# VectorE's image warp with two product buffers, sums placed between the next products

**Profile.** How to read it: one execution, slowest core, us unless ns; L and a number is a source line. 1 busy time by engine, 2 the same in 40 slices (tenths; PEclk the granted TensorE clock), 3 DMA queues, 4 the chain that set the end, 5 groups by cost and what they waited for, 6 DMA issues and landing times.

```text
span 2140.8 us, 52085 instructions
## 1 busy us (share of the span) xinstructions
PE 1998.4 (93%) x15230; PEld 1427.3 (67%) x15230; DVE 1912.5 (89%) x6474; ACT 981.5 (46%) x2612; POOL 1018.6 (48%) x1066
## 2 busy tenths in 40 slices
PE   4559999999999999999999999999999999999996
PEld 2346667776676777667667777766776776667773
DVE  8888999899899989899999999999999999999942
ACT  2433444454444444444444445444444454445432
POOL 5324554454365536436545555565545554555201
PEclk9779999999999999999999999999999999999998
DMA  9965555665566656555655665565556555654322
GB/s 217 242 174 126 125 138 144 144 158 140 127 141 143 144 135 161 145 131 130 151 136 135 163 151 141 135 141 141 143 137 165 143 139 120 152 140 120 96 78 69
DMA packets 336149, 302.98 MB, mean 142 GB/s; under 512 B 187010, under 2 KB 255692, under 8 KB 335482
## 3 DMA queue, kind: packets, MB, share of 16 engines
q1 hardware_dynamic: 290074, 184.03, 35.2%
q0 software_dynamic: 42624, 109.35, 21.8%
q10 hardware_dynamic: 3168, 6.29, 1.0%
HBM read 273.71 MB, written 65.70 MB: 159 GB/s over the span
## 4 chain that ended last, share of the span: by engine, by line
PE 84%; DVE 10%; issue 4%; DVEq 1%; another core or an unknown queue 0%; DMA 0%; ACT 0%; SPq 0%; POOL 0%; ACTq 0%; POOLq 0%
PE bank L1374 29%; PE bank L1412 28%; PE bank L1406 5%; PE bank L1230 4%; DVE work L883 3%; PE bank L1306 3%; PE bank L1381 2%; PE bank L1349 2%; PE bank L1359 2%; PE bank L1332 2%; PE bank L1423 2%; PE bank L1390 1%; DVE work L897 1%; DVE work L901 1%; PE bank L1314 1%
## 5 line engine op out<-in xcount | busy, mean ns | idle before, releaser
L607 POOL DMA_INDIRECT work<-strips,gather_now x512 | 736.2, 1438 | 159.0 <-issue 136.4
L1374 PE MATMUL bank<-x1T,wiT 128*128 128x256 f16 x6144 | 753.6, 273 | 13.9 <-issue 13.0
L1412 PE MATMUL bank<-woT,hidden_parts 128*128 128x512 f16 x3072 | 747.4, 379 | 0.0
L1374 PEld LDWEIGHTS bank<-x1T,wiT 128*128 128x128 f16 x6144 | 597.4, 98 | 149.9 <-issue 56.3
L883 DVE TENSOR_TENSOR work<-work 128x72 f32<-128x72 f32 x4096 | 681.6, 283 | 11.7 <-issue 3.5
L1199 ACT ACTIVATE hidden<-bank 128x256 f32<-128x256 f32 x512 | 196.5, 384 | 669.9 <-PE bank L1381 365.1
L1412 PEld LDWEIGHTS bank<-woT,hidden_parts 128*128 128x128 f16 x3072 | 279.4, 98 | 242.2 <-issue 1.1
L603 POOL TENSOR_TENSOR gather_now<-group_now,no_offset 128x8 int32<-128x8 int32 x64 | 40.8, 637 | 705.2 <-DVE work L883 693.5
L1406 PE MATMUL bank<-hidden_parts,experts 128*128 128x128 f16 x2048 | 198.1, 219 | 0.0
L1201 ACT ACTIVATE hidden_parts<-bank 128x256 f16<-128x256 f32 x512 | 195.4, 382 | 0.0
L947 DVE TENSOR_TENSOR hidden_parts<-hidden,hidden_parts 128x512 f16<-128x512 f32 x256 | 177.3, 692 | 17.9 <-ACT hidden_parts L1201 12.6
(11 more groups left out here) (201 smaller groups left out, 2431.9 us busy)
## 6 DMA issues: line engine op xcount, KB each, us to landing
strips<-in_x_dram SPq DMA_DIRECT2D x64, 532.0 KB
lw<-in_L_cond_W_dram SPq DMA_DIRECT2D x128, 256.0 KB, 3.0
xs<-in_x_dram SPq DMA_DIRECT2D x64, 256.0 KB, 4.0
experts<-ib_dram SPq DMA_DIRECT2D x64, 256.0 KB
gamma_b<-in_L_cond_gamma_dram SPq DMA_DIRECT2D x64, 256.0 KB, 4.5
x<-in_L_cond_beta_dram POOLq DMA_DIRECT2D x64, 256.0 KB, 5.7
out_dram<-y SPq DMA_DIRECT2D x64, 256.0 KB, 2.1
work<-strips,gather_now POOLq DMA_INDIRECT x512
```

The lines of the kernel that those rows point to most:

```text
L607: g.indirect_dma_start(out=win[:, k, gi, :], out_offset=None, in_=first_half if isinstance(a, int) and a == 0 else flat, in_offset=bass.In ...
L1374: t.matmul(b[:, 0:2 * T], wiT[:, ws, m, tile(f)], x1T[:, xs_, m, :], start=(m == 0 and ws + xs_ == 0), stop=False)
L1412: last = t.matmul(down_ps[k][:, :], hidden_parts[:, hs, f % RING, k * T:(k + 1) * T], woT[:, ws, f, :], start=(first and n == 0), stop=False)
```

**Timings so far.**

| what | value |
|---|---|
| time, median of three | 2117.67 us |
| profiled execution's span | 2140.8 us |
| TensorE busy | 1998.4 us, 93% |
| VectorE busy | 1912.5 us, 89%, 6474 instructions |
| ScalarE busy | 981.5 us, 46% |
| GpSimd busy | 1018.6 us, 48% |
| chain that ended last | PE 84%, DVE 10%, issue 4% |

**Computes.**

```python
x = x + rigid_transform(x, dx, angle)      # bilinear gather, zero outside
x = x + lora_ffn(x, expert)                # 512 -> 2048 -> 512, relu, low-rank parts by expert
x = x + masked_pooling(x, prompt_type)     # tanh scores, softmax under a mask
x = x + adapter_layernorm(x, language)     # 512 -> 128 -> 512, layer norm, gamma, beta by language
# rigid_transform, for every output pixel:
out = gather(iy0, ix0) * (wy0 * wx0) + gather(iy0, ix1) * (wy0 * wx1) \
    + gather(iy1, ix0) * (wy1 * wx0) + gather(iy1, ix1) * (wy1 * wx1)
```

**Patch.** A second product buffer of 128 x 2304 takes space in `experts` that held scratch of ScalarE's `moments` (which now writes into `beta_b`). Half 0 of an image goes to one buffer and half 1 to the other, so the sums of a half are cut into single instructions that stand between groups of four products of the next half, and their waits are for steps two or more places back. In the first body, before the buffer is free, both halves use the one buffer. Offsets are loaded in chunks of eight registers straight from `offs`, with no copy into `offs_now`, and the chunks are spread over the body. Sixteen products of the next pair's first half, which stood at the end of the body, now stand among the sums of the last half; `hidden_low(7)` and `adapted(1)` stand before `add_warp(1)`; eight products of half 1 stand before `mask_scores(1)`. ScalarE's `hat` steps move from 5, 8, 11 and 15 to 1, 6, 10 and 13.

```diff
-LOADED = 32
+CHUNK = 8
...
-        unread = experts[:, cuts_now[-1]:cuts_now[-1] + 8 * D].bitcast(fp32).rearrange("p (k n d) -> p k n d", k=2, n=2)
+        N_PROD = TAPS * TAPS * D // 2
+        prod_b = experts[:, cuts_now[-1]:cuts_now[-1] + 2 * N_PROD].bitcast(fp32)
...
+            prods = [buf.rearrange("p (a b j g i) -> p a b j g i", a=TAPS, b=TAPS, g=NG, i=GP) for buf in (prod, prod_b)]
+            by_column_tap = [buf.rearrange("p (a b m) -> p a b m", a=TAPS, b=TAPS) for buf in (prod, prod_b)]
+            steps_done = [0]
+            summed, turned = [0, 0], [0]
...
-                def take_offsets(k, w=w, par=1 - q):
-
-                    dve.wait_ge(pix_in[2 * par + k], (w - par) * 24 + 48)
-                    count[0] += 1
-                    v.tensor_copy(offs_now[:, :], offs[:, 2 * par + k, :]).then_inc(dve_chain, 1)
-
-                def load_offsets(h, start, end):
-
-                    v.load(regs[start:end], offs_now[0:1, h * HALF + start:h * HALF + end])
+                def offsets(half, part, w=w, par=1 - q):
+
+                    k, h = half // 2, half % 2
+                    if h == 0 and part == 0:
+                        dve.wait_ge(pix_in[2 * par + k], (w - par) * 24 + 48)
+                    names = [f"offset_{w}_{half}_{part * CHUNK + r}" for r in range(CHUNK)]
+                    window[w, half, part] = [ctx.enter_context(v.register(name)) for name in names]
+                    first = h * HALF + part * CHUNK
+                    v.load(window[w, half, part], offs[0:1, 2 * par + k, first:first + CHUNK])
...
+                            ge(dve, dve_chain, summed[buf])
+                            if only_buffer or h == 1:
+                                ge(dve, x1_ready, n)
+                        at = v.snap(window[w, half, m // CHUNK][m % CHUNK], min_val=0, max_val=OFF_MAX, donate=True)
...
-                def sums(k, h, then=None):
-
-                    half = slice(h * D // 2, (h + 1) * D // 2)
-                    total = by_column_tap[:, 0]
-                    link(v.tensor_tensor(total, total, by_column_tap[:, 1], ALU.add))
-                    count[0] += 1
-                    v.tensor_tensor(total, total, by_column_tap[:, 2], ALU.add).then_inc(dve_chain, 1)
-                    if then is not None:
-                        load_offsets(then, 0, 12)
-                    dve.wait_ge(dve_chain, count[0])
-                    v.tensor_tensor(total, total, tap_rows[:, 0, :, half], ALU.mult).then_inc(taps_used, 1)
-                    if then is not None:
-                        load_offsets(then, 12, 24)
-                    dve.wait_ge(taps_used, w * 4 + (k * 2 + h + 1))
-                    if k == 0:
-                        add_fractions(w, 1, h, 1 - q)
+                        at_step[half] = signal(last)
+
+                def add_column(half, b):
+
+                    h = half % 2
+                    taps_of = by_column_tap[0 if only_buffer else h]
+                    if b == 1 and h == 1:
+                        dve.wait_ge(win_used, w * 2 + (half // 2 + 1))
+                    else:
+                        dve.wait_ge(dve_chain, at_step[half])
+                    at_step[half] = signal(v.tensor_tensor(taps_of[:, 0], taps_of[:, 0], taps_of[:, b], ALU.add))
+
+                def weigh_rows(half):
+
+                    h = half % 2
+                    total = by_column_tap[0 if only_buffer else h][:, 0]
+                    dve.wait_ge(dve_chain, at_step[half])
+                    v.tensor_tensor(total, total, tap_rows[:, 0, :, h * D // 2:(h + 1) * D // 2],
+                                    ALU.mult).then_inc(taps_used, 1)
+
+                def next_fractions(half):
+
+                    dve.wait_ge(taps_used, w * 4 + (half + 1))
+                    if half < 2:
+                        add_fractions(w, 1, half, 1 - q)
                     elif there(i, -2):
-                        add_fractions(w + 1, 0, h, q)
-                    count[0] += 1
-                    v.tensor_tensor(warp_sum[:, half], total[:, 0], total[:, 1], ALU.add).then_inc(dve_chain, 1)
-                    if then is not None:
-                        load_offsets(then, 24, HALF)
-                    dve.wait_ge(dve_chain, count[0])
-                    link(v.tensor_tensor(warp_sum[:, half], warp_sum[:, half], total[:, 2], ALU.add))
+                        add_fractions(w + 1, 0, half - 2, q)
+
+                def add_row(half, a):
+
+                    h = half % 2
+                    out = warp_sum[:, h * D // 2:(h + 1) * D // 2]
+                    total = by_column_tap[0 if only_buffer else h][:, 0]
+                    if a == 1:
+                        dve.wait_ge(taps_used, w * 4 + (half + 1))
+                        ge(dve, dve_chain, turned[0])
+                        at_step[half] = signal(v.tensor_tensor(out, total[:, 0], total[:, 1], ALU.add))
+                    else:
+                        dve.wait_ge(dve_chain, at_step[half])
+                        at_step[half] = signal(v.tensor_tensor(out, out, total[:, 2], ALU.add))
+                        summed[0 if only_buffer else h] = at_step[half]
...
+                def turn_warp(k):
+
+                    dve.wait_ge(dve_chain, at_step[2 * k + 1])
+                    at_step[2 * k + 1] = signal(v.transpose(warped.rearrange("p (w c j) -> p j w c", w=2, j=GP),
+                                                            warp_sum[:, :].rearrange("p (j w c) -> p j w c", w=2, j=GP)))
+                    turned[0] = at_step[2 * k + 1]
...
+                if isinstance(i, int) and i == 0:
+                    dve.wait_ge(inputs_out, 16 * (1 + 2 * E))
+                    dve.wait_ge(experts_out, 16 * (1 + 4 * E))
+                if warp:
+                    offsets(1, 2)
+                    add_column(0, 1)
+                    offsets(1, 3)
+                    products(1, 0, 4)
+                    add_column(0, 2)
                 hidden_low(1)
+                if warp:
+                    offsets(2, 0)
+                    weigh_rows(0)
                 if tail:
                     mask_scores(0)
+                if warp:
+                    next_fractions(0)
+                    products(1, 4, 8)
+                    add_row(0, 1)
                 if there(i, 2):
                     finish(i - 2)
+                if warp:
+                    offsets(2, 1)
+                    add_row(0, 2)
                 if tail:
                     mask_scores(1)
                 if warp:
-                    products(0, 1, 0, 8)
+                    products(1, 8, 16)
                 hidden_low(2)
                 if warp:
-                    products(0, 1, 8, HALF)
-                    take_offsets(1)
-                    sums(0, 1, 0)
+                    offsets(2, 2)
+                    products(1, 16, HALF)
+                    add_column(1, 1)
+                    offsets(2, 3)
                 hidden_low(3)
+                if warp:
+                    products(2, 0, 4)
+                    add_column(1, 2)
+                    offsets(3, 0)
+                    products(2, 4, 8)
+                    weigh_rows(1)
+                    products(2, 8, 12)
+                    next_fractions(1)
+                    add_row(1, 1)
+                    offsets(3, 1)
+                    products(2, 12, 16)
+                    add_row(1, 2)
+                    products(2, 16, 20)
+                    turn_warp(0)
                 if tail:
                     add_pooled(0)
                 if warp:
                     add_warp(0)
+                    offsets(3, 2)
+                hidden_low(4)
+                if warp:
+                    products(2, 20, 24)
                 if tail:
                     add_pooled(1)
                 if warp:
-                    products(1, 0, 0, HALF // 2)
-                hidden_low(4)
-                if warp:
-                    products(1, 0, HALF // 2, HALF)
-                    sums(1, 0, 1)
+                    products(2, 24, HALF)
+                    add_column(2, 1)
+                    offsets(3, 3)
                 hidden_low(5)
                 if warp:
-                    products(1, 1, 0, 24)
+                    products(3, 0, 4)
+                    add_column(2, 2)
+                    if ahead:
+                        offsets(0, 0, w + 1, q)
+                    products(3, 4, 8)
+                    weigh_rows(2)
+                    products(3, 8, 12)
+                    next_fractions(2)
+                    add_row(2, 1)
+                    if ahead:
+                        offsets(0, 1, w + 1, q)
+                    products(3, 12, 16)
+                    add_row(2, 2)
+                    products(3, 16, 24)
                 hidden_low(6)
                 if warp:
-                    products(1, 1, 24, HALF)
+                    if ahead:
+                        offsets(0, 2, w + 1, q)
```

(184 more changed lines are left out.)

**Effect.** Run time went up by 2.1%.

The changed kernel takes 2161.52 us, median of four runs (2154.89 to 2168.47), against 2117.54 us before: a ratio of 1.021, 95% interval 1.0196 to 1.0224. It is slower by 2%, and outside the range that was forecast. The profiled execution, at 2157.16 us with a span of 2155.5, is one of the shorter ones.

The account below looks back on a forecast made before the run. TensorE was taken as the bound, waiting on VectorE's add_warp(1). A net 0.7 us a pair, at most 21 us and some 16 in practice, less about 2 at the start, gave 14 us: predicted 2104 us, range 2082 to 2130.

Parts of the forecast that it names:

- TensorE is the bound, and what can be given back is its wait of about 0.9 us a pair for add_warp(1): TensorE, steady pairs: it waits almost only ahead of the x1 transposes, 26.6 us over 29.5 pairs; little more can be gained.
- The stretch on VectorE from mask_scores(1) to the end of add_warp(1) decides: VectorE, each pair: after its 1.27 us wait at mask_scores(1) it works 38.4 us without a pause, to add_warp(1)'s end.
- This stretch becomes 0.7 us shorter: 3.2 removed, 2.5 added: VectorE up to add_warp(1): overlaps, links and copies save 3.2 us; eight more products, hidden_low(7) and adapted(1) add 2.5.
- mask_scores(1) stays tied to TensorE: VectorE at mask_scores(1): it waits there for TensorE, 1.27 us in the pair shown, so the deciding work starts there.
- Nothing else adds to a pair: Steady pairs: only VectorE's removed and added work was counted, net 0.7 us a pair earlier, at most 21 us over 31.
- The strongest way to a slower end: register loads that show: VectorE's eight-register chunks, some 0.65 us each: with 1.3 us a pair showing, add_warp(1) comes 0.6 us later, about 2136 us.
- The start costs about 2 us, as the loads for the second pair stand bare: Kernel start: four register loads for the second pair are not hidden; 16 registers took 1.34 us, so about 2 us lost.

**Why the prediction was wrong.**

The main cause of the slowdown is where two pieces of work were put in program order, not what they cost. The larger is a `hat` of ScalarE, four instructions of 2.3 us in all that make weights for the taps. Moved from step 5 to step 1 it stands ahead of the copy of xT, the transposed x2, that TensorE waits for. With that one move the kernel before goes from 2121.64 to 2144.75 us. Of the 1.17 us by which a pair grew, from 61.05 to 62.22, the hat makes 0.95 in the kernel before and 0.88 in the changed one, which still takes 61.34 us a pair without it. The other is 16 products of the next pair, moved ahead of add_warp(1); they use up the time that the pipelining saved. With them put back behind it, and nothing else, the changed kernel goes from 1.021 to 0.9979 of the time before. With both cured, TensorE waits for almost nothing (0.3 us in 1800) and the kernel takes 2089.23 us, 0.985 of the time before.

- *TensorE is the bound, and what can be given back is its wait of about 0.9 us a pair for add_warp(1).* Right: with both pieces of work out of the way a pair takes 60.15 us in place of 61.05. The changed kernel itself gave none of it back. That TensorE waits almost only there was not a full reading of the trace of before: it also waits 13.0 us of 43.4 ahead of the up products, in ten pairs of that execution that were longer than the others.
- *The stretch on VectorE from mask_scores(1) to the end of add_warp(1) decides.* Right as far as it goes: taking the 16 products out of it took away the whole wait of TensorE for add_warp(1), 1.16 us a pair in the changed kernel, and 1.18 us off each pair.
- *This stretch becomes 0.7 us shorter: 3.2 removed, 2.5 added.* Mis-sized. It went from 38.81 to 38.65 us in the pairs shown. With 2.5 added as forecast, some 2.7 were removed, not 3.2. The sums run faster without links, but two of the three half images that are summed in the stretch still wait for the last products ahead of them, which was counted as saved; the rest of the gap was not split.
- *mask_scores(1) stays tied to TensorE.* This failed. VectorE now waits 1.96 us at mask_scores(0), and between the two lie more products, fractions and row sums than before. So mask_scores(1) starts 1.00 us behind the start of its score product on TensorE, where it was 0.53. The 0.47 lost here is more than the 0.16 won in the stretch.
- *Nothing else adds to a pair.* This is the step that cost most. The forecast listed VectorE's work alone and gave the move of ScalarE's hats no term, though the diff showed it. The copy of xT that now stands behind the hat frees the bank for TensorE's second transposes of x2: TensorE waits 0.77 us there, and they start 0.92 us later in the pair. The scores come later by that, and so do mask_scores and add_warp(1). That is why it cannot be slack that the wait for add_warp(1) takes up: both waits are on one chain, and curing them singly gave 0.88 and 1.18 us a pair, together 2.07.
- *The strongest way to a slower end: register loads that show.* It did not happen. A load of eight registers takes 0.60 us at the median of 512, ten of them start from mask_scores(1) to add_warp(1), and VectorE's timeline marks no pause there. The Trainium skill, "Perfetto Trace Analysis", section Sequencer Loop, says that a sequencer pushes an engine's instructions into a queue and works on control instructions itself. The trace agrees: these loads run while VectorE works.
- *The start costs about 2 us, as the loads for the second pair stand bare.* The pause is there: VectorE stands still for 2.25 us ahead of the first products of that pair, behind four loads of 0.6 to 0.7 us. That the first pair also ends some 2 us later than in the trace of before is no measure of it. The first pair opens 4.4 us earlier and is 6.3 us longer; in it VectorE waits 1.76 us for a store out of the memory that the second buffer takes and 3.77 us for a gather, TensorE waits 8.2 us for VectorE, and the granted clock is 0.50 from 184 to 194 us (188 to 191 before). And in the kernel before with one hat moved, with VectorE's program unchanged, the first pair ended at 189.0 us in place of 194.8. What the change costs at the start stays open.

What stays open besides: two of the four timed runs of the changed kernel lie at 2166 to 2168 us and two at 2155 to 2157. In the run with the hat alone cured, three late gathers lengthened three pairs by some 4.3 us each, about as much as that difference, but no longer run of the changed kernel was profiled. And it was not tested which part of the change brings a pair to 60.15 us once both places are cured, the second buffer or the new order of the other work.

**What to carry to other kernels.**

Work that is moved earlier on a busy engine is paid by whatever stands behind it in program order, so for every line that a diff moves, on every engine, ask which consumer the next instruction serves. VectorE here is tied to the bounding engine at two points: where it last waits for TensorE, and where it hands over what TensorE waits for. Time saved counts only between the two: fill an engine's waits behind its handover, as the 16 products did when they were put back, rather than put more ahead of it. A wait that shows elsewhere is slack only if it does not lie on the same chain; curing each alone and both together tells that in three runs.

**What the runs showed of the hardware.**

A wait between two VectorE instructions costs about 0.11 us: additions of 128 x 768 linked by a semaphore start 0.98 us apart (1024.23 and 1025.21 before), and with an independent instruction behind them the next starts after 0.87 (1031.47 and 1032.34 after), for instructions of 0.95 us in both. The Trainium skill, "VectorE: DVE Perf Modes", section The DRAIN you can't avoid, says of its own test, eight copies in a row, that "the semaphore costs nothing extra here". In this case the measurement differs and decides.

GpSimd's issue of one gather takes 0.95 us at most times, and some take far more. Of 512, 24 took over 3 us before and 60 in the changed kernel. Of these 60, 28 are one in each steady pair, of 7.63 to 7.67 us: the first issue for the second image of a pair, while VectorE runs the last sums with the 16 products among them. With the 16 products put back behind add_warp(1) no issue of 7.6 us is left, and 33 take over 3 us. Why the issue takes longer there was not tested.

In the run with the hat alone cured, TensorE's granted clock fell from full to half in the three pairs in which a gather came late: TensorE had waited 3.7 to 3.9 us, and in one of them the clock was 0.50 from 994 to 996 us, 1.2 of 2.4 GHz. In the other steady pairs of that run, with waits of 1.2 us, it stayed full.
